# A KAN gate and a dynamic-filter block on 32 images: mixing filters two images ahead, and the order of the rounds rearranged

## What was changed

The per-image part is reordered on all engines, without a change of what is computed.

- `mix` runs two images ahead instead of one. ScalarE copies the slot mix out of bank 3 into `w_slot`, two buffers (`slot_mix`, in the place of `spectrum`, with the same 128x512 form), and `terms` reads the spectrum from PSUM bank 2 and the slot mix from `w_slot`.
- The priming matmul leaves `mix` and becomes `prime(i + 1)`, after `waves_of(i + 1)`.
- `compose` runs a round later: `compose(i - 1)` right behind `waves_onto(i)`. `folded_copy`, `unfold` and `finish` follow a round later too.
- TensorE's order is `waves_onto(i)`, `compose(i - 1)`, `waves_of(i + 1)`, `prime(i + 1)`, `mix(i + 2)`, `turn_route` in odd rounds, `expand(i + 3)`, `reduce(i)`. VectorE's is `products(i)`, `even_sum(i + 2)`, inserted routing work, `finish(i - 2)`, `terms(i + 1)`, `spatial(i + 2)`.
- The second half's routing comes in smaller pieces, one a round: in rounds 0 to 3, 6, 7 and 9 to 12 on VectorE; TensorE's `logits(1)` in round 4 and its turn in round 5; ScalarE's pieces in rounds 4, 8, 11 and 12. In `logits(1)` the second branch's matmuls go to the other half of bank 6 and wait for the first's (`conv_logits`). TensorE's wait for `rt_dup` at 4 stands ahead of round 13.
- The last image has a bank of its own, `total_last` (bank 6), so that `terms(31)` need not wait for `products(30)`. TensorE's `logits_read` wait moves ahead of its priming.
- Before round 0, TensorE no longer runs `waves_of(1)`; it runs `mix(1)` and `turn_route(1)`.

```diff
@@ scalar
-            def spectrum(i):
-                act.wait_ge(dft_done, i + 1)
...
-                act.activation(spec[:, :, :, :].rearrange("p m a s -> p (m a s)"), bank[2], ACT.Identity).then_inc(spec_ready, 1)
+            def slot_mix(i, p):
+                act.wait_ge(slot_done, i + 1)
+                if not isinstance(i, int) or i >= 2:
+                    act.wait_ge(re_ready, 2 * i - 2)
+                    act.wait_ge(im_ready, i - 1)
+                act.activation(w_slot[p][:, :, :, :].rearrange("p m a s -> p (m a s)"), bank[3], ACT.Identity).then_inc(w_ready, 1)
             def round_of(i, pair, j, between=None):
-                spectrum(i + 1)
-                if j == 0:
-                    route_copy(pair + 1)
+                if not isinstance(i, int) or i >= 1:
+                    folded_copy(i - 1)
+                slot_mix(i + 2, j)
+                if j:
+                    route_copy(pair + 2)
+                rectified(i + 3)
                 y_copy(i)
+                square(i + 3, 1 - j)
                 if between:
                     between()
-                rectified(i + 3)
-                folded_copy(i)
-                square(i + 3, 1 - j)
+            extras = {4: lambda: logits_copy(1), 8: lambda: exponentials(1), 11: lambda: repeated_part(1, 0),
+                      12: lambda: repeated_part(1, 1)}
@@ vector
-            def terms(i):
-                dve.wait_ge(spec_ready, i + 1)
-                dve.wait_ge(slot_done, i + 1)
+            def terms(i, p, total=total):
+                dve.wait_ge(dft_done, i + 1)
+                dve.wait_ge(w_ready, i + 1)
+                dve.wait_ge(primed, i + 1)
...
-                tt(total[:, :, :, 2:P], spec[:, :, :, 2:P], mixed_slot[:, :, 0, 2:P].unsqueeze(2).broadcast_to(wide_shape), ALU.mult).then_inc(re_ready, 1)
+                tt(total[:, :, :, 2:P], spec[:, :, :, 2:P], w[:, :, 0, 2:P].unsqueeze(2).broadcast_to(wide_shape), ALU.mult).then_inc(re_ready, 1)
             def round_of(i, p, between=None):
                 products(i)
                 even_sum(i + 2, p)
-                spatial(i + 1, 1 - p)
                 if between:
                     between()
-                terms(i + 1)
-                if not isinstance(i, int) or i >= 1:
-                    finish(i - 1)
+                if not isinstance(i, int) or i >= 2:
+                    finish(i - 2)
+                terms(i + 1, 1 - p)
+                spatial(i + 2, p)
...
+            extras = {0: first_windows, 1: lambda: window_corners(1), 2: lambda: image_sums(1, (0,)), 3: lambda: image_sums(1, (1,)),
+                      6: lambda: logits(1), 7: lambda: centred(1), 9: lambda: routing(1, (0,)), 10: routing_first,
+                      11: lambda: routing_next(0), 12: lambda: routing_next(1)}
@@ gpsimd
             with pool.Fori(1, NB // 2 - 1) as j:
                 for p in range(2):
-                    unfold(2 * j + p - 1)
-                    fold(2 * j + p + 1)
+                    fold(2 * j + p)
+                    unfold(2 * j + p - 2)
                     odd_sum(2 * j + p + 2, p)
@@ tensor
+            def prime(i, rows, dst=bank[5]):
+                if not isinstance(i, int) or 1 <= i < NB - 1:
+                    pe.wait_ge(prod_ready, 2 * i)
+                mm(dst, ident_b[rows, :], filters[rows, :], start=True, stop=False).then_inc(primed, 1)
             def mix(i, pair, j, branches=(0, 1)):
                 pe.wait_ge(rt_out, pair + 1)
...
                 if not isinstance(i, int) or i >= 1:
                     pe.wait_ge(qt_ready, i)
-                    pe.wait_ge(re_ready, 2 * i)
-                    pe.wait_ge(im_ready, i)
+                    pe.wait_ge(w_ready, i)
             def round_of(i, pair, j, half=0, between=None):
                 waves_onto(i)
                 if not isinstance(i, int) or i >= 1:
-                    waves_of(i + 1, 1 - j)
-                mix(i + 1, pair + j, 1 - j)
-                if j == 0:
-                    turn_route(pair + 1, half)
+                    compose(i - 1, pair + 2)
+                waves_of(i + 1, 1 - j)
+                prime(i + 1, rows_of(1 - j, 0))
+                mix(i + 2, pair + 1, j)
+                if j:
+                    turn_route(pair + 2, half)
+                expand(i + 3)
...
                 reduce(i)
                 if between:
                     between()
-                    compose(i, pair + 2)
...
-                expand(i + 3)
-                if not between:
-                    compose(i, pair + 2)
+            for i in range(HALF - 3):
+                round_of(i, i // 2, i % 2, 0, {4: lambda: logits(1), 5: lambda: turn_logits(1)}.get(i))
             pe.wait_ge(rt_ready, 6)
             pe.wait_ge(rt_dup, 4)
```

More of the change, by code:

```diff
@@ L448, in _ @@
             fold(0)
+            odd_sum(2, 0)
             fold(1)
-            odd_sum(2, 0)
-            unfold(0)
-            fold(2)
             odd_sum(3, 1)
@@ L652, in _ @@
             route_hidden(7)
-            spectrum(0)
             rectified(1)
@@ L891, in edges, with windows @@
                                           flat[:, :, 0:SIDE:SIDE - 1, 0:SIDE:SIDE - 1]))
-            def windows(half):
+            def windows(half, last=True):
                 its = slice(half * NIT // 2, (half + 1) * NIT // 2)
@@ L933, in _, with image_sums @@
             windows(0)
-            def image_sums(half):
+            def image_sums(half, groups=range(2)):
                 dve.wait_ge(zeroed, 4)
@@ L946, in image_sums @@
                 r2_b = r2_p[:, :].rearrange("p (n g j) -> p n g j", g=2, j=2)[:, its]
-                for g in range(2):
+                for g in groups:
                     rows_g = slice(HID * g, HID * g + HID)
@@ L1051, in _ @@
             spatial(0, 0)
-            terms(0)
-            edges(7, 8)
+            terms(0, 0)
+            spatial(1, 1)
             def round_of(i, p, between=None):
@@ L1088, in _ @@
             products(NB - 2)
-            spatial(NB - 1, 1)
-            terms(NB - 1)
+            finish(NB - 4)
+            terms(NB - 1, 1, total_last)
+            products(NB - 1, total_last)
             finish(NB - 3)
-            products(NB - 1)
             finish(NB - 2)
@@ L1256, in logits @@
                     pe.wait_ge(r2_ready, 2 * NIT)
-                    pe.wait_ge(relu_ready, 6)
                 else:
@@ L1265, in logits @@
                 for f in range(NF):
[L1266 to L1269 removed]
+                    last = mm(bank[7 - half][NB * f:NB * f + NB, 0:MED], win_p[last_pair, PAIRS - 1, :], sp_t[last_pair, PAIRS - 1, f, :],
+                              start=False, stop=True)
+                    if not half:
+                        last = mm(bank[4][NB * f:NB * f + NB, 0:MED], r2_p[:, :], rwf_t[:, f, :], start=True, stop=True)
+                if half:
+                    last.then_inc(conv_logits, 1)
+                    pe.wait_ge(conv_logits, 1)
+                    for f in range(NF):
+                        last = mm(bank[6][NB * f:NB * f + NB, MED:2 * MED], r2_p[:, :], rwf_t[:, f, :], start=True, stop=True)
                 last.then_inc(logits_done, 1)
@@ L1402, in _ @@
             expand(2)
-            waves_of(1, 1)
+            pe.wait_ge(r2_ready, 2 * NIT)
+            prime(0, rows_of(1, 0))
             mix(0, 0, 0, (1,))
+            mix(1, 0, 1)
+            turn_route(1, 0)
             def round_of(i, pair, j, half=0, between=None):
@@ L1445, in _ @@
             for odd in range(2):
-                last = mm(bank[6][:, 0:HW], y_sb[:, odd, :], inverse_all[:, odd, :], start=(odd == 0), stop=(odd == 1))
+                last = mm(bank[5][:, 0:HW], y_sb[:, odd, :], inverse_all[:, odd, :], start=(odd == 0), stop=(odd == 1))
             last.then_inc(last_done, 1)
```

209 lines of the change are left out of this document (108 added, 101 removed).

## The program it belongs to

```python
x = x + gate(_gn(x)) * _gn(x)              # gate: channel means through two KAN layers
x = x + dynamic_filter_block(_gn(x))
```

```python
routeing         = softmax(mean of conv1x1(relu(conv1x1(relu(conv1x1(x))))), over 4 filters)     # [4, 256]
spatial_routeing = softmax(mean of conv3x3(relu(conv3x3(x))), over 4 filters)                    # [4, 256]
xp  = star_scale * square(relu(x @ w_pw1.T)) + star_bias         # 256 channels
xf  = rfft2(xp)
weight         = einsum('fc,hwf->hwc', routeing, complex_weights)        # mix of 4 frequency filters
spatial_weight = einsum('fc,hwf->hwc', spatial_routeing, spatial_weights) # mix of 4 pixel filters
out = xp * spatial_weight + irfft2(xf * weight)
out = out @ w_pw2.T                                               # back to 128 channels
```

## Baseline

| | us |
|---|---|
| median of 3 runs (266.45, 271.32, 271.5) | 271.32 |
| time of the profiled execution | 266.08 |
| its span, first to last instruction | 264.3 |
| PE busy | 237.5 (90%) |
| DVE busy | 200.8 (76%) |
| ACT busy | 146.6 (55%) |
| POOL busy | 116.9 (44%) |

### Its profile

How to read it: one execution, slowest core, us unless ns; L and a number is a source line. 1 busy time by engine, 2 the same in 40 slices (tenths; PEclk the granted TensorE clock), 3 DMA queues, 4 the chain that set the end, 5 groups by cost and what they waited for, 6 DMA issues and landing times.

```text
span 264.3 us, 6929 instructions
## 1 busy us (share of the span) xinstructions
PE 237.5 (90%) x2257; PEld 183.6 (69%) x2257; DVE 200.8 (76%) x549; ACT 146.6 (55%) x348; POOL 116.9 (44%) x205
## 2 busy tenths in 40 slices
PE   0587899999999997879988889999999999999983
PEld 0587755554545455766877778898888888888872
DVE  3898999956959237995688998877878788787772
ACT  2034686466958565553555466565655756656550
POOL 2332542100000022655464566675766757667561
PEclk9999999999999999999999999999999999999999
DMA  7999100000000000001010001000010000101001
GB/s 222 353 319 341 84 2 2 1 4 2 0 2 0 2 0 4 1 21 42 0 42 20 24 20 42 21 30 32 22 40 20 27 33 20 40 20 35 27 20 63
DMA packets 9485, 13.22 MB, mean 50 GB/s; under 512 B 732, under 2 KB 8924, under 8 KB 9332
## 3 DMA queue, kind: packets, MB, share of 16 engines
q1 hardware_dynamic: 9428, 12.80, 14.9%
q10 hardware_dynamic: 32, 0.08, 0.2%
HBM read 8.69 MB, written 4.19 MB: 49 GB/s over the span
## 4 chain that ended last, share of the span: by engine, by line
PE 75%; DVE 16%; issue 4%; DMA 3%; ACT 1%; SPq 0%; DVEq 0%; ACTq 0%
PE bank L1196 19%; PE bank L1366 11%; PE bank L1314 9%; PE bank L1304 9%; PE bank L1291 7%; PE bank L1377 6%; PE bank L1327 4%; DMA x_all<-in_x 3%; DVE bank L1021 2%; PE bank L1211 2%; PE bank L1262 1%; PE bank L1335 1%; PE bank L1134 1%; PE bank L1355 1%; DVE t_im L1023 1%
## 5 line engine op out<-in xcount | busy, mean ns | idle before, releaser
L430 POOL TENSOR_TENSOR eo<-xp 128x256 f32<-128x256 f32 x32 | 28.4, 888 | 44.2 <-ACT xp L607 44.2
L436 POOL TENSOR_TENSOR qt_eo<-qt 128x256 f32<-128x256 f32 x32 | 23.3, 727 | 55.7 <-DVE qt L1010 55.7
L1196 PE MATMUL bank<-z_all,split_h 128*64 128x450 f16 (+2 forms) x320 | 37.4, 374 | 1.0 <-ACT z_all L517 1.0
L1366 PE MATMUL bank<-later_sb,prod 128*128 128x128 f32 x256 | 36.4, 285 | 0.8 <-DVE prod L1032 0.8
L1314 PE MATMUL bank<-later_sb,qt_eo 128*128 128x128 f32 x256 | 34.2, 276 | 0.9 <-DVE bank L1022 0.9
L1366 PEld LDWEIGHTS bank<-later_sb,prod 128*128 128x128 f32 x256 | 31.1, 191 | 4.4 <-issue 3.4
L1304 PE MATMUL bank<-later_sb,eo 128*128 128x128 f32 x256 | 33.9, 275 | 0.0
L1314 PEld LDWEIGHTS bank<-later_sb,qt_eo 128*128 128x128 f32 x256 | 31.1, 192 | 1.7 <-DVE bank L1022 1.5
L1304 PEld LDWEIGHTS bank<-later_sb,eo 128*128 128x128 f32 x256 | 31.1, 192 | 0.4 <-issue 0.4
L1010 DVE SCALAR_TENSOR_TENSOR qt<-xp,shift,bank 128x512 f32<-128x512 f32 x32 | 23.9, 747 | 9.4 <-PE bank L1335 9.4
L614 ACT ACTIVATE spec<-bank 128x512 f32<-128x512 f32 x32 | 19.1, 598 | 21.4 <-PE bank L1304 20.6
(11 more groups left out here) (179 smaller groups left out, 470.8 us busy)
## 6 DMA issues: line engine op xcount, KB each, us to landing
x_all<-in_x SPq DMA_DIRECT2D x8, 512.0 KB, 9.7
out<-x_all SPq DMA_DIRECT2D x32, 128.0 KB, 1.7
sp_t<-in_branch_s SPq DMA_DIRECT2D x1, 2560.0 KB, 14.8
later_sb<-in_later SPq DMA_DIRECT2D x1, 918.5 KB, 10.3
sym_all<-in_sym SPq DMA_DIRECT2D x1, 292.5 KB
early_sb<-in_early SPq DMA_DIRECT2D x1, 278.0 KB, 3.4
rwf_t<-in_branch_r SPq DMA_DIRECT2D x1, 256.0 KB, 13.4
kan_sb<-in_kan ACTq DMA_DIRECT2D x1, 80.8 KB, 3.1
```

What stands on the lines that cost most here:

```text
L430: pool.tensor_tensor(eo[p][:, 1, :], xp[p][:, 0, :], xp[p][:, 1, :], ALU.subtract).then_inc(odd_ready, 1)
L436: pool.tensor_tensor(qt_eo[:, 0, :], qt[:, 0, :], qt[:, 1, :], ALU.add).then_inc(q_folded, 1)
L1196: last = mm(dst[:, :, rows_out, cols_out], w[:, t, :], pixels(z_all[:, b:b + 2, part, :])[:, :, rows_in, cols_in], start=(n == 0 and t in ...
L1366: last = mm(bank[1][:, odd * C:(odd + 1) * C], prod[:, m, odd].rearrange("p a s -> p (a s)"), pw2_t[:, m, :], start=(m == 0), stop=(m == 1))
```

## Forecast, written ahead of the run

TensorE was taken to bound late rounds, TensorE and VectorE together the first ten. Gains 1.7 + 3.7 + 2.5 = 7.9 us gave 258.2 by the profiled run, 263.4 by the median; 261 was put down, range 254.5 to 267.5.

## On the chip

New time over old: 0.951, so faster.

| | before | after |
|---|---|---|
| median, us | 268.88 (4 runs, 266.33 to 271.5) | 253.44 (4 runs, 252.15 to 254.13) |
| profiled execution, us | 266.08 | 253.25 |
| its span, us | 264.3 | 251.5 |
| PE busy, us | 237.5 (90%) | 230.1 (91%) |
| DVE busy, us | 200.8 (76%) | 205.1 (82%) |

The ratio is 0.951, interval 0.946 to 0.956: 4.9% faster. It leaves out two slow runs of the kernel before (271.32 and 271.5), which its median of 268.88 still holds.

What follows compares the result with a forecast made beforehand.

Steps and rivals of the forecast that it cites:

- What bounds the kernel: Late rounds are paced by TensorE, busy 83.11 of 84.52 us; the first ten lose time between TensorE and VectorE.
- TensorE in a plain round: Rounds 13 to 27: matmul groups, one late load and half a turn sum to 4.45 us instead of 4.70, gaining 3.7.
- the better rival: No collisions on VectorE and 4.30 us a round on TensorE: gain 11.6, 254.5 us by the profiled run; chance 0.10.
- The waits that go: On TensorE, prime no longer waits for products, nor compose for y_copy.
- VectorE and GpSimd: odd_sum meets even_sum and a fold meets finish: +0.2 us a round, making VectorE's round 3.9 plus inserted work.
- The slower rival: GpSimd's collisions make VectorE the bound at 4.98 us a round, 276 us; decides from 0.9 lost a round; chance 0.08.
- terms' swapped operands and ScalarE: Swapping terms' PSUM and SBUF inputs, bounded at 0.1 us a round, taken as nothing; ScalarE's slot_mix copy costs nothing.
- The start: Ahead of round 0, copying slot_mix(0) before terms(0) loses 0.7 us; round 0 starts at about 102.6.
- The first rounds: To round 13, each takes the larger of 3.9 plus inserted VectorE work and 4.4 (4.5 with a turn); gain 1.7 us.
- The stop in round 12: TensorE waits ahead of round 13 for ScalarE's last repeated copy, behind y_copy and square: some 0.9 us once.
- The tail: Rounds 28 to 30 take 11.6 us instead of 14.1, gain 2.5; round 30 takes 3.2, round 31 to the end stays 7.5.
- That it does what it says: Rival: terms still waits for waves_of(i + 1) and prime(i + 1) of its own round, costing 0 to 0.2 us; no chance given.

Runs made afterwards that it cites:

- 8: The changed kernel with one more VectorE reduction of 256 elements, read by nobody, in every round: 253.91 us, ratio 0.9525.
- 10: The changed kernel with three more VectorE reductions, read by nobody, in every round: 266.15 us, ratio 0.997.
- 11: The changed kernel with compose(i - 1) moved behind the mix, and ScalarE's slot_mix and folded_copy swapped: 272.71 us, ratio 1.022.
- 5: The changed kernel with compose(i - 1) moved behind expand, still a round late: 260.88 us, ratio 0.978.
- experiment 4: The changed kernel with compose(i) back in its own round, order reduce, expand, compose, mixing still two ahead: 268.36 us, ratio 1.007.
- 6: The changed kernel with seven filler matmuls, read by nobody, in TensorE's pauses ahead of round 0: 252.43 us, ratio 0.9476.
- 7: The changed kernel with TensorE's wait for the repeated copies moved from ahead of round 13 to that round's turn_route: 253.07 us, ratio 0.950.
- 2: The changed kernel with VectorE's second-half routing back in whole steps in fewer rounds: 253.78 us, ratio 0.9575.
- 3: The kernel before with only the routing spread as in the changed kernel: 270.57 us in the median of four runs.
- 9: The changed kernel with both filler matmuls ahead of round 0 and the later wait for the repeated copies: 251.26 us, ratio 0.942.

## Afterwards

### Why the prediction was right or wrong

**What bounds the kernel.** Right for the late rounds. After the change they are TensorE's (76.12 of 76.15), and one more operation on VectorE doesn't move them (8). For the kernel before, this rests on the busy times and the chain alone. VectorE stood 0.38 us behind: three more operations, and it is the bound (10).

**TensorE in a plain round: the first term that failed, 2.0 us.** The sum of 4.45 held the matmul groups (3.12 and 0.65, both measured within 0.01), one late load of 0.1 (measured: expand takes 0.76 behind the mix and 0.66 elsewhere), half a turn of 0.06 (0.075), and 0.52 for prime and mix. That last one is 0.33. I had read it off a trace in which the prime is always released late, and took it for the price of the five matmuls. It was partly the price of the wait. In the changed kernel's timeline the five start at 174.46, 174.46, 174.47, 174.58 and 174.59, side by side; where products release the prime, in 11, the prime starts at 202.00 and the mix at 202.20. In the plain rounds of 5 and 11 prime and mix lose the same 0.21 and 0.22 us again, with compose moved so that the prime comes just as products end. Over 15 late rounds 0.19 is 2.8 us more gain than forecast; 2.0 of it shows, since half a turn, the edges between groups and round 13 (4.46) came 0.05 dearer a round. So the better rival's 4.30 was right, though not for its reason (it had no late load at all).

**The waits that go.** Right, both. No wait of the prime on products is left, and compose finds y_sb ready. The second one is worth 0.24 in compose itself and 0.2 in the waves_onto behind it in the order of experiment 4; in the plain round of the kernel before compose took 0.53, and the 0.08 that I had counted is all that shows there.

**VectorE and GpSimd.** The collisions came, and larger than my 0.2 a round: finish 0.95 for 0.61, the folds 0.96 and 0.91 for 0.73, even_sum only 578 ns for 517 in the mean (odd_sum lost its own, 0.89 to 0.73). The round from 176.51, all engines:

```profile
177.53 0.73 POOL L431 TENSOR_TENSOR eo<-xp 128x256 f32<-128x256 f32 x1 [0.88 <-ACT xp L608]
...
178.12 0.48 DVE L1025 SCALAR_TENSOR_TENSOR eo<-xp,shift 128x256 f32<-128x256 f32 x1
178.21 0.97 POOL L437 TENSOR_TENSOR qt_eo<-qt 128x256 f32<-128x256 f32 x1
...
178.51 0.95 DVE L1059 SCALAR_TENSOR_TENSOR x_all<-x_all,coef,waves 128x256 f32 x1
...
179.13 0.91 POOL L438 TENSOR_TENSOR qt_eo<-qt 128x256 f32<-128x256 f32 x1
```

odd_sum has all but ended when even_sum starts, so I had the wrong pair; it is the fold on finish. By the Trainium skill's page "SBUF — State Buffer", section "Who interferes with whom", the one of two such instructions that starts later is blocked until the other has ended. The trace agrees at both places. The fold starts at 178.21, 0.09 behind even_sum, which also reads two operands from SBUF, and takes 0.24 more than the 0.73 it needs alone. finish starts at 178.51, behind the fold, and ends at 179.46, 0.28 after the fold's end; even_sum ended 0.27 after odd_sum's end in the earlier trace rows. In experiment 10 the fold starts first (189.07) and keeps its 0.72, and even_sum, 0.04 behind it, takes 0.97. With starts within 0.05 of each other, even_sum is the one that grows in the other order too: in the earlier trace rows, which the prediction leaned on, it starts 0.05 ahead and takes 1.05, in round 2 of the changed kernel 0.01 ahead and takes 1.03. No run here settles why.

The sum bore these collisions without loss: 0.38 a round is still left ahead of products. The slower rival decided from 0.9 us of lost time a round; experiment 10 added 0.98 on VectorE and came out level with the kernel before. That threshold was about right, and part of why the real loss stayed under it is that the collisions don't add: when VectorE runs later, finish no longer meets the fold.

**terms' swapped operands and ScalarE.** Nothing, as taken: 678 ns for 680; slot_mix 598 ns, 32 times.

**The start.** Forecast a loss of 0.7, measured 0.1. The prime of round 0 starts at 100.00, as spectrum(0) no longer stands in ScalarE's queue; I had not followed that queue (read from the two traces, not tried). What I had no term for is the clock: behind the pauses of 0.86 and 0.81 ahead of round 0 it fell in this execution, which cost about 1 us (6).

**The first rounds: the second term that failed, 2.3 us.** Their forecast list sums to 68.0, measured 65.69, though round 0 holds the 1 us of the clock. Round 4 (7.3, is 7.56), 7, 8 and 10 are within 0.3. Too long were round 9 by 0.58, round 11 by 0.64, rounds 12 and 2 by 0.3: I had charged VectorE's round at 3.9 + x, with 0.2 for collisions in the 3.9 and x from the durations. Round 11 shows what it is instead:

```profile
158.38 0.42 DVE L1054 TENSOR_TENSOR prod<-bank,t_im 128x256 f32<-128x256 f32 x1
...
159.44 0.95 DVE L1016 TENSOR_TENSOR rt_res<-logit,rt_cols 128x256 f32<-128x256 f32 x1
...
160.64 0.48 DVE L1059 SCALAR_TENSOR_TENSOR x_all<-x_all,coef,waves 128x256 f32<-128x256 f32 x1
```

The next products start at 163.04, 4.66 later, and VectorE has no pause in between, so it does bound this round. But the inserted steps take 1.20 of it (159.44 to 160.64), where I had 1.4, and the rest is 3.46: with the inserted work ahead of it, finish comes after the fold and takes 0.48. So the base was 0.4 too dear in the very rounds that VectorE bounds. In rounds 2, 10 and 12 even_sum met a fold instead (0.83 to 1.03 for 0.48) and took back most of that. In round 0 the inserted steps take 1.4 (105.14 to 106.52), where I took 2.3. The stop in round 12 is there as described, behind y_copy, square and the repeated copy (166.36, 166.64 and 167.26 in the chain), and costs 0.8 for 0.9 (7).

**The tail.** 2.6 for 2.5. Round 30 takes 3.35 for 3.2. Round 31 to the end takes as long as before, 7.7 for 7.6.

**That it does what it says.** It does: neither VectorE's terms nor the mix has a wait of note in the late rounds.

**From the sum to the number.** By the profiled run the forecast was 258.2, measured 253.25: 4.9 short, 2.9 of it before round 13 (0.6 at the start, 2.3 in rounds 0 to 12) and 2.0 in rounds 13 to 27. Two terms failed, then: VectorE's base of 3.9 us in the first rounds, which was 3.46, and prime and mix at 0.52 us, which take 0.33 when nothing releases them late. I had added 2.8 because the shown median lay above the profiled time; the changed kernel's runs lie close to its profiled one. So the median of 253.44 fell 1.1 us under my lower bound of 254.5. Direction and mechanism held, up to these two terms; the size was 12.8 us by the profiled executions, where my sum had 7.9. The chances have a slip of their own: by the parts given, faster comes to 0.63 and same to 0.31, not 0.65 and 0.29.

**The routing in pieces.** I had argued its rounds one by one and never priced the alternative. It is worth nothing (2), and without the rest costs 1 to 3 us (3).

### What to carry to other kernels

Here, on an engine that is 98% busy, a wait that was released just in time still cost 0.1 to 0.25 us each time it opened, in the instructions behind it: try to put one group of other work between a producer's end and the instruction that needs it. Two reorderings may each be worth nothing, or cost, and be worth 8% of the round together: here deferring compose lengthens the loop over mix, spatial and fold until mixing goes a round further ahead. Before charging a collision between two engines to every round, work out which instructions still meet when one of the engines runs later. When a group is moved, list what shares its bank as well as what it reads.

### What the runs showed of the hardware

Five small matmuls with 32 rows each start side by side when they are all free to run (174.46 to 174.59), and take 0.33 us together; when the first is released by a semaphore just then, the same five take 0.52 to 0.55 (5 and 11).

The granted clock fell to 0.50 for two microseconds after a stretch in which TensorE was busy for 2.33 of 4.00 us. It did not where TensorE was busy for 3.91 (9), nor in three profiles in which it was busy for 2.23 (2, 4 and 5). So such pauses make a fall likely here, 17 of 20 runs, and not certain. Seven matmuls that nobody reads were worth 1 us.

Where a VectorE instruction with two operands from SBUF and a GpSimd instruction that reads SBUF met, the later one grew (with starts within 0.05 us of each other it was VectorE's): even_sum from 0.47 to 0.97 behind a fold (10), the fold from 0.73 to 0.97 behind even_sum, finish from 0.48 to 0.95 behind a fold.

Which of terms' two float32 operands lies in PSUM and which in SBUF made no difference: 680 and 678 ns for 128x504 elements.
